# Cross-network recommender tower: first group in three pieces, three product buffers, delayed sums, a masked block-diagonal x

### Which function is being tuned?

```python
def cross(inputs, f0, f1, f2):
    x0 = xk = inputs                      # (512, 39, 16)
    outs = []
    for W in (f0, f1, f2):
        b, f, d = x0.shape
        g = xk.shape[1]
        z = jnp.einsum('bfd,bgd->bfgd', x0, xk).reshape(b, f * g, d)
        cur = jnp.einsum('bpd,pm->bmd', z, W)
        outs.append(cur)
        xk = cur
    return jnp.sum(jnp.concatenate(outs, axis=1), axis=-1)

e = jnp.stack([tbl_0[ids[:, 0]], ..., tbl_38[ids[:, 38]]], axis=1)
h = jnp.concatenate([cross(e, f0, f1, f2), dense_ctx], axis=1)
h = jnp.maximum(h @ W_top1 + b_top1, 0.0)
h = jnp.maximum(h @ W_top2 + b_top2, 0.0)
y = h @ W_top3
```

### Which lines change?

The first group goes through gather, layer 0 and the split in pieces of 1, 1 and 2 tiles in place of 2 and 2. There are three buffers `prod` in place of two; the last join of a tile is made one or two tiles later (`join_early`), and `contract_d` and its store run two tiles behind, at the seventh step of a tile in place of its end. The block-diagonal x of the first group is made by VectorE with a mask (`first_samples_apart`); later groups keep the transfers. `s_sb` has one buffer in place of two. The second half of the layer-1 weights (parts 2 and 3) is loaded by ScalarE's queue behind the first piece's transfers, where part 2 was loaded at the start and part 3 by SyncE's queue. The places of the woven work are set anew.

```diff
-HB = GB // 2
-HC = GC // 2
-HSLOTS = (HB + COPIES - 1) // COPIES
+
+FIRST = [(0, 1), (1, 2), (2, GT)]
+FSLOTS = [((hi - lo) * TB + COPIES - 1) // COPIES for lo, hi in FIRST]
...
+NPROD = 3
...
-L2_AT, Z2_AFTER = 14, 8
-H1_AT, H1_AFTER = 17, 10
-H2_AT, H2_AFTER = 24, 14
-Y_AT, Y_AFTER = 31, 19
-
-HALF_Z_AFTER = (1, 2, 3, 4)
-HALF_R_AT, HALF_R_OUT_AFTER = 9, 6
-HALF_L0_AT = (8, 10, 11, 12, 13, 14, 15)
-HALF_CHI_AFTER, HALF_CLO_AFTER = 9, 6
-Z_AFTER_0 = (9, 10, 11, 12)
-R_AT_0, R_OUT_AFTER_0 = 23, 14
-L0_AT_0 = (27, 29, 30, 32, 33, 35, 36)
-CHI_AFTER_0, CLO_AFTER_0, SUM_AFTER_0 = 21, 14, 15
+L2_AT, Z2_AFTER = 18, 10
+H1_AT, H1_AFTER = 19, 11
+H2_AT, H2_AFTER = 22, 13
+Y_AT, Y_AFTER = 24, 14
+
+S_AT, S_OUT_AFTER = 6, 4
+
+FIRST_R_AT, FIRST_R_OUT_AFTER = (None, 1, 11), (None, 0, 6)
+FIRST_Z_AFTER = (None, (0, 0, 0, 0), (4, 4, 5, 5))
+FIRST_L0_AT = (None, (3, 4, 4, 5, 5, 6, 6), (12, 13, 13, 15, 15, 16, 16))
+FIRST_CHI_AFTER, FIRST_CLO_AFTER = (None, 3, 9), (None, 2, 6)
+APART_AFTER = (7, 8, 9, 10)
+W1_LAST_AFTER = 0
+Z_AFTER_0 = (11, 12, 13, 14)
+R_AT_0, R_OUT_AFTER_0 = 30, 18
+L0_AT_0 = (32, 33, 34, 35, 36, 37, 38)
+CHI_AFTER_0, CLO_AFTER_0, SUM_AFTER_0 = 22, 15, 15
 W1_PARTS = [(0, 10), (10, 20), (20, 30), (30, 39)]
-WARM = (14, 8, 14)
+WARM = (6, 8, 12)
...
+def join_place(t):
+
+    return (t + 2, 0) if t < 2 * GT else (t + 1, 0)
...
-            order.append(("S", t - 1))
-    return {x: i for i, x in enumerate(order + [("S", NT - 1)])}
+            if t >= 2 and at % NQ == S_AT:
+                order.append(("S", t - 2))
+    return {x: i for i, x in enumerate(order + [("S", NT - 2), ("S", NT - 1)])}
...
-        s_sb = sb("s_sb", [P, 2, F1, P])
-        w1_stage = s_sb[:, :, :, :].rearrange("p a f b -> p (a f b)")[:, 0:NF * H]
-        prod = sb("prod", [P, 2, NSLOT, H])
+        s_sb = sb("s_sb", [P, F1, P])
+        w1_stage = s_sb[:, :, :].rearrange("p f b -> p (f b)")[:, 0:NF * H]
+        prod = sb("prod", [P, NPROD, NSLOT, H])
...
-            for h in range(2):
-                if h:
-                    for c, (j0, j1) in enumerate(PAIRS):
-                        sp.wait_ge(half_b_in[0][c], (j1 - j0) * 16)
-                    w1_load(sp, 3)
-                lo, hi = h * HC, (h + 1) * HC
-                sp.wait_ge(half_gathered[h], HSLOTS * 16)
-                for i in range(COPIES):
-                    n = min(HSLOTS, HB - HSLOTS * i) * D
-                    sp.dma_start(x_place(0, lo + i * HSLOTS * D, n),
-                                 gathered_rows(0, i, h * HSLOTS * D, n)).then_inc(half_out[h], 16)
-                sp.wait_ge(half_out[h], COPIES * 16)
-                if h:
-                    sp.dma_start(a3[:, 0, lo:hi], x_first(0, lo, hi)).then_inc(half_a3_in[h], 16)
+            sp.dma_start(own[:, :], apart).then_inc(const_in, 16)
+            sp.dma_start(idx_raw[:, :, slots(0).stop:], ids).then_inc(rest_in, 16)
+            for i, (lo, hi) in enumerate(FIRST):
+                cols, m = slice(lo * P, hi * P), FSLOTS[i]
+                sp.wait_ge(first_gathered[i], m * 16)
+                for k in range(COPIES):
+                    n = min(m, (hi - lo) * TB - m * k) * D
+                    sp.dma_start(x_place(0, lo * P + k * m * D, n),
+                                 gathered_rows(0, k, sum(FSLOTS[:i]) * D, n)).then_inc(first_out[i], 16)
+                sp.wait_ge(first_out[i], COPIES * 16)
+                if i:
+                    sp.dma_start(a3[:, 0, cols], x_first(0, lo * P, hi * P)).then_inc(first_a3_in[i], 16)
                 for c, (j0, j1) in enumerate(PAIRS):
                     for j in range(j0, j1):
-                        if h or j % 2 == 0:
-                            sp.dma_start(z[:, 0, j, lo:hi],
-                                         x_dram[0, COPIES * j:COPIES * j + KP, lo:hi]).then_inc(half_b_in[h][c], 16)
+                        if i or j % 2 == 0:
+                            sp.dma_start(z[:, 0, j, cols],
+                                         x_dram[0, COPIES * j:COPIES * j + KP, cols]).then_inc(first_b_in[i][c], 16)
             sp.wait_ge(xbd_zero, 1)
-            samples_apart(0)
...
-                    act.wait_ge(xbd_in[g % 2], g // 2 * TB * 16)
+                if g == 2:
+                    act.wait_ge(first_apart, GT)
+                elif g > 2:
+                    act.wait_ge(xbd_in[g % 2], nth(g - 2) * TB * 16)
...
-            for i in (0, 1, 2):
+            for i in (0, 1):
                 w1_load(act, i)
-            for i in (0, 1, 2):
+            for i in (0, 1):
                 w1hi_out(i)
-            act.wait_ge(half_out[0], COPIES * 16)
-            act.dma_start(a3[:, 0, 0:HC], x_first(0, 0, HC)).then_inc(half_a3_in[0], 16)
+            cols = slice(0, FIRST[0][1] * P)
+            act.wait_ge(first_out[0], COPIES * 16)
+            act.dma_start(a3[:, 0, cols], x_first(0, 0, cols.stop)).then_inc(first_a3_in[0], 16)
             for c, (lo, hi) in enumerate(PAIRS):
                 for j in range(lo, hi):
                     if j % 2:
-                        act.dma_start(z[:, 0, j, 0:HC], x_dram[0, COPIES * j:COPIES * j + KP, 0:HC]).then_inc(half_b_in[0][c], 16)
-            r_half_out(0)
+                        act.dma_start(z[:, 0, j, cols], x_dram[0, COPIES * j:COPIES * j + KP, cols]).then_inc(first_b_in[0][c], 16)
+            for i in (2, 3):
+                w1_load(act, i)
+            first_r_out(0)
             chi_out(0, 0)
-            w1hi_out(3)
+            w1hi_out(2)
             act.wait_ge(w0_done, 1)
             for t in range(NT):
                 g, n = divmod(t, GT)
                 turn = g // TG - 1 if g % TG == 0 and g else None
-                if t >= 2:
-                    act.wait_ge(cur1_done, t - 1)
+                if t >= NPROD:
+                    act.wait_ge(cur1_done, t - NPROD + 1)
...
+                    if t >= 2 and k == S_OUT_AFTER:
+                        s_out(t - 2)
...
-                if t:
-                    s_out(t - 1)
+            s_out(NT - 2)
...
+            def first_products(i, c):
+                (lo, hi), (j0, j1) = FIRST[i], PAIRS[c]
+                cols = slice(lo * P, hi * P)
                 if c == 0:
-                    dve.wait_ge(half_a3_in[h], 16)
-                dve.wait_ge(half_b_in[h][c], (hi - lo) * 16)
-                nc.vector.tensor_tensor(z[:, 0, lo:hi, cols], z[:, 0, lo:hi, cols],
-                                        a3[:, 0, cols].rearrange("p (o c) -> p o c", o=1).broadcast_to([KP, hi - lo, HC]),
+                    dve.wait_ge(first_a3_in[i], 16)
+                dve.wait_ge(first_b_in[i][c], (j1 - j0) * 16)
+                nc.vector.tensor_tensor(z[:, 0, j0:j1, cols], z[:, 0, j0:j1, cols],
+                                        a3[:, 0, cols].rearrange("p (o c) -> p o c", o=1).broadcast_to([KP, j1 - j0, (hi - lo) * P]),
                                         ALU.mult).then_inc(z_done, 1)
+
+            def first_samples_apart(n):
+
+                if n == 0:
+                    dve.wait_ge(const_in, 32)
+                dve.wait_ge(aux_out, AUX["R", 0, next(i for i, (lo, hi) in enumerate(FIRST) if lo <= n < hi)] + 1)
+                nc.vector.tensor_tensor(xbd[:, 0, n, :, :], xr[:, 0, n:n + 1, :].broadcast_to([P, TB, F1]),
+                                        own[:, :].rearrange("p (b o) -> p b o", o=1).broadcast_to([P, TB, F1]),
+                                        ALU.mult).then_inc(first_apart, 1)
...
+            def join_early(t):
+
+                v = prod[:, t % NPROD, :, :]
                 dve.wait_ge(dve_step, t * 2 + 2)
                 dve.wait_ge(pool_step, t * 3 + 2)
                 nc.vector.tensor_tensor(v[:, 0:4, :], v[:, 0:4, :], v[:, 12:16, :], ALU.add).then_inc(joined, 1)
...
-            nc.vector.memset(xbd[:, :, :, :, :], 0.0).then_inc(xbd_zero, 1)
+            nc.vector.memset(xbd[:, 1, :, :, :], 0.0).then_inc(xbd_zero, 1)
...
             w1lo_out(1)
+            for c in range(len(PAIRS)):
+                first_products(0, c)
+            clo_out(0, 0)
             w1lo_out(2)
-            for c in range(len(PAIRS)):
-                half_products(0, c)
-            clo_out(0, 0)
-            w1lo_out(3)
             for t in range(NT):
                 g, n = divmod(t, GT)
                 for k in range(len(DVE_Q)):
                     fused(t, k)
                     at = n * len(DVE_Q) + k
                     if g == 0:
-                        for c in range(len(PAIRS)):
-                            if at == HALF_Z_AFTER[c]:
-                                half_products(1, c)
-                        if at == HALF_CLO_AFTER:
-                            clo_out(0, 1)
-                            sum_cur0(0)
+                        for i in range(1, len(FIRST)):
+                            for c in range(len(PAIRS)):
+                                if at == FIRST_Z_AFTER[i][c]:
+                                    first_products(i, c)
```

(160 more changed lines are left out.)

18 lines of the change are left out of this document (6 added, 12 removed).

### Where does the old version spend its time?

One profiled execution on the slowest core, in us unless ns is written; L12 is line 12 of the kernel. 1 busy time (PEld: TensorE's weight loads), 2 busy tenths in 40 slices (PEclk: granted clock), 3 DMA queues, 4 the chain that ended last, 5 costly groups with the idle time before them and its releaser, 6 DMA issues.

```text
span 671.8 us, 10383 instructions
## 1 busy us (share of the span) xinstructions
PE 652.2 (97%) x2906; PEld 499.1 (74%) x2906; DVE 512.8 (76%) x1330; ACT 460.8 (69%) x1604; POOL 461.5 (69%) x437
## 2 busy tenths in 40 slices
PE   4899999999999999999999999999999999999998
PEld 3576768677797777768688686867779777777877
DVE  4389888889836788888883689888984678888880
ACT  3275869687745777869583595968774577786971
POOL 6788797978754587878783469797865468644540
PEclk9899999999999999999999999999999999999999
DMA  7528824050310321414140040504032032130000
GB/s 188 138 66 236 228 45 138 9 137 11 102 45 3 100 48 48 99 23 124 20 127 7 20 122 8 140 8 137 12 96 52 2 99 49 48 98 0 1 0 1
DMA packets 45967, 47.64 MB, mean 71 GB/s; under 512 B 17686, under 2 KB 30213, under 8 KB 45782
## 3 DMA queue, kind: packets, MB, share of 16 engines
q1 hardware_dynamic: 39279, 43.15, 23.1%
q0 software_dynamic: 5664, 1.38, 2.6%
q10 hardware_dynamic: 967, 2.46, 1.3%
HBM read 40.40 MB, written 5.24 MB: 68 GB/s over the span
## 4 chain that ended last, share of the span: by engine, by line
PE 93%; DMA 3%; SPq 1%; ACT 1%; POOL 1%; DVE 1%; issue 1%; ACTq 0%
PE ring L625 21%; PE ring L626 21%; PE ring L627 21%; PE cur_ps L664 14%; PE aux L683 5%; PE aux L677 5%; PE aux L695 2%; PE aux L643 1%; PE aux L700 1%; DMA eg<-tables,idx 1%; POOL eg L327 1%; PE cur_ps L652 1%; SPq L257 1%; DMA x_by_field<-eg 1%; DMA z<-x_by_field 1%
## 5 line engine op out<-in xcount | busy, mean ns | idle before, releaser
L373 ACT ACTIVATE prod<-ring,xr 128x128 f32<-128x128 f32 x1472 | 413.7, 375 | 128.5 <-PE ring L627 119.1
L522 DVE SCALAR_TENSOR_TENSOR prod<-ring,xr,prod 128x128 f32<-128x128 f32 x1024 | 285.9, 343 | 108.6 <-PE ring L627 87.8
L625 PE MATMUL ring<-w1hi,chi 128*128 128x512 f32 (+1 forms) x640 | 304.5, 476 | 0.9 <-DVE clo L508 0.9
L626 PE MATMUL ring<-w1lo,chi 128*128 128x512 f32 (+1 forms) x640 | 249.6, 390 | 0.0
L627 PE MATMUL ring<-w1hi,clo 128*128 128x512 f32 (+1 forms) x640 | 249.6, 390 | 0.0
L327 POOL DMA_INDIRECT eg<-tables,idx x177 | 191.5, 1082 | 48.9 <-issue 48.1
L625 PEld LDWEIGHTS ring<-w1hi,chi 128*128 128x128 f32 x640 | 120.5, 188 | 49.6 <-issue 22.1
L626 PEld LDWEIGHTS ring<-w1lo,chi 128*128 128x128 f32 x640 | 121.0, 189 | 47.6 <-issue 21.6
L627 PEld LDWEIGHTS ring<-w1hi,clo 128*128 128x128 f32 x640 | 120.3, 188 | 25.9
L336 POOL TENSOR_TENSOR prod<-prod 128x512 f32<-128x512 f32 x64 | 94.5, 1477 | 51.6 <-DVE prod L522 51.5
L339 POOL TENSOR_TENSOR prod<-prod 128x512 f32<-128x512 f32 x64 | 88.2, 1379 | 43.0 <-DVE prod L522 39.2
(11 more groups left out here) (65 smaller groups left out, 238.1 us busy)
## 6 DMA issues: line engine op xcount, KB each, us to landing
z<-x_by_field SPq DMA_DIRECT2D x105, 240.0 KB, 5.2
a<-x_by_field SPq DMA_DIRECT2D x15, 240.0 KB
x_by_field<-eg SPq DMA_DIRECT2D x30, 110.0 KB
eg<-tables,idx POOLq DMA_INDIRECT x177, 2.6
w_sb<-w SPq DMA_DIRECT2D x1, 2496.0 KB, 9.9
xbd<-xr SPq DMA_DIRECT2D x128, 10.0 KB
s_sb<-w ACTq DMA_DIRECT2D x3, 640.0 KB, 10.5
x_by_field<-eg SPq DMA_DIRECT2D x15, 100.0 KB
```

Of the source, the lines that this page charges most:

```text
L373: ins = nc.scalar.activation(prod[:, t % 2, FQ * k + i, :], bank(t, q)[:, i * H:(i + 1) * H], ACT.Copy, scale=xr[:, g % 2, n, f:f + 1])
L522: ins = nc.vector.scalar_tensor_tensor(out=v, in0=bank(t, q)[:, i * H:(i + 1) * H], scalar=xr[:, g % 2, n, f:f + 1], in1=v, op0=ALU.mult, ...
L625: nc.tensor.matmul(o, chi[:, g % 2, c], w1hi[:, w], start=True, stop=False)
L626: nc.tensor.matmul(o, chi[:, g % 2, c], w1lo[:, w], start=False, stop=False)
```

### How fast was the old version?

| | before |
|---|---|
| median of 3 runs, us | 672.98 (672.52 to 673.59) |
| profiled execution, us | 673.57 |
| its span, us | 671.8 |
| TensorE matmul (PE) busy, us | 652.2 (97%) |
| VectorE (DVE) busy, us | 512.8 (76%) |
| ScalarE (ACT) busy, us | 460.8 (69%) |
| GpSimd (POOL) busy, us | 461.5 (69%) |
| PE busy in the 190 us from 110 to 300 | 189.94 |
| PE busy in the 24 us from 26 to 50 | 22.48 |
| PE busy in the 20 us from 50 to 70 | 18.70 |

### Did it help?

Slower: a run takes 3.1% more time than it did.

The change makes the kernel slower: 694.38 us (690.62 to 697.62, 6 runs) against 673.06 us (672.52 to 674.09), a ratio of 1.0312 with the interval 1.0275 to 1.0350. The profiled execution took 694.54 us, its span is 692.6 us.

The account below looks back on a forecast made before the run. The prediction took TensorE to set the pace from the first layer-1 matmul on, so only the start, first-group stalls and turns could move. It summed 6.9 - 3 - 2 + 2 + 0.5, about 4 us less: 668.8 us, between 664.5 and 673.0.

Parts of the forecast that it names:

- The start: Ahead of the first layer-1 matmul, at 30.10 us: fewer gather slots, narrower transfers and matmuls start layer 1 6.9 us earlier.
- No steady wait to remove, so later sums cost nothing: TensorE, busy throughout 110 to 300 us: third product buffer and later sums have no steady wait to remove; no term.
- Three us lost in the first group: First group: third set of 14 layer-0 matmuls adds 3 us, new stalls 2 us, old stalls gone 2 us.
- Weights late, VectorE behind: First group: VectorE falls behind, late weights stall the first tile by 6 us, giving 675 us; slower overall had chance 0.11.
- Turns, 0.5 us better: At a turn: three TensorE waits of some 1.2 us go, layer 2 waits about 1 us for its store; net gain 0.5 us.

### Why was the prediction wrong?

It forecast 668.8 us and faster; 694.4 us were measured. The main cause of the slowdown, in one sentence: the last join of the first eight tiles was put two tiles late in VectorE's order, GpSimd stood idle behind it, and the gathers of the next groups stood behind GpSimd's wait. With that join one tile earlier and nothing else changed, the kernel takes 682.9 us, so 11.5 of the 21.3 us are shown to be its price. In the kernel with the first group in two halves, that join and the gathers of group 2 put back together take 693.3 us to 678.9.

Point by point:

- *The start.* The prediction put the first layer-1 matmul at 23.3 us, 6.9 us earlier: 3.9 from three gathers fewer, 1 from narrower transfers and products, 2 from narrower matmuls of layer 0. It came at 22.91 us, so the sum was right, but in part by luck. The write-out of the first piece began only 2.4 us earlier (13.33 us against 15.73), since its last gather took 6.63 us to land in place of 5.15; transfers and products saved 2.1 us, and the matmuls 2.45 (2.09 us in place of 4.54). About 1.7 us of the last is the clock and not the width: in the profiled execution before the change the mean granted clock in those 4.54 us was 0.62, in the 2.09 us after it 1.00.
- *No steady wait to remove, so later sums cost nothing.* TensorE hardly waited there before the change, so the first half was right. The second was never worked out: the later sums have no term in the forecast's sum, and this is the step that failed. The prediction asked whether a third buffer removes a wait of TensorE, and not who stands behind the moved join. GpSimd works in order: early sums, gathers, last sums. In the changed kernel it waited 13.52 us for the join of tile 0, group 2 was written out at 81.4 us in place of 70.6, and TensorE lost 10.7 us in tiles 4 to 10; with the join one tile earlier the wait was 7.24 us, the write-out came at 76.6, and 1.15 us were lost there. The change had also taken four gathers out of the place ahead of that wait; with them put back and the join still late the kernel took 690.3 us. The Trainium skill, page "PSUM — Partial Sum Buffer", section "Engine vs sequencer instructions", says that the queues of ScalarE, VectorE and GpSimdE are strictly first in, first out; the trace agrees, since no gather passes the waiting sum in those 13.52 us.
- *Three us lost in the first group: 3 for a further set of layer-0 matmuls, 2 of new stalls, less 2 of old ones.* The stalls were mis-sized: 11.9 us went between the first layer-1 matmul of tile 0 and that of tile 4. A set of 14 narrow layer-0 matmuls took 2.09 us, less than the 3 allowed; but TensorE was idle for 8.5 us of this stretch, against 1.9 before. The second piece needs a round trip to DRAM and back of its own, so TensorE waited 2.44 us for its rows in the second step of tile 0; pair products late on VectorE made it wait 2.0 us for layer 0 of the pieces and as much for that of group 1; 1.2 us more were for the sum of tile 0, which is the late join again. Behind two of these waits the granted clock fell to 1.2 GHz for 3.4 us, some 1.7 us of work each. With the join and the gathers put right, the kernel with three pieces took 685.4 us and the one with two halves 678.9: the pieces, with the weight loads and places set for them, cost 6.5 us, where the prediction had them gain. The clock has a large part in that: 10.2 us at 1.2 GHz in the profiled execution with pieces, none with halves. While the late join holds up GpSimd the pieces cost next to nothing more (694.4 us with, 693.3 without), since the same time is then lost a group later.
- *Weights late, VectorE behind.* This was the way to a slower kernel that the prediction named, at 675 us. No wait of TensorE in the trace ends on the second half of the weights, but these 1.2 MB were loaded just when the second piece went out, and its write-out took 4.21 us, the first piece's 1.86; whether the one slows the other was not tried. VectorE's order did matter, not through the first group alone: in the steady part the join stands ahead of a pair product that TensorE waits for, 0.3 us in a group as a rule and up to 1.0. With the products first, in the kernel with halves and the earlier join, the time went from 678.9 to 674.05 us.
- *Turns, 0.5 us better.* Wrong in the sign. The prediction read 1.2 us of ScalarE in the chain of waits as a wait of TensorE. In those 1.2 us, from 205.9 to 207.1, TensorE was busy for 1.14 (the row below, PE first) with two steps of layer 1; the chain names what ended last, not who was idle. So there was nothing to gain, and the new place of layer 2 costs three waits of 0.9 us for the store, close to the 1 us foreseen for each.

```profile
205.90:207.10 1.20, 1.14 (x6) 0.72 (x4) 0.55 (x3) 1.17 (x5) 0.98 (x1) 1.00 0.12 6
```

With halves, the earlier join, the old gather places and the products first, what is left of the change (mask, three product buffers, later sums, one buffer of sums) is level with the kernel before: 674.05 us, 1.0008 (0.9996 to 1.0020). Level is a balance here: in the profiled executions the four tiles 16 to 19, with a turn in them, take 51.91 us in place of 51.03, while the twelve tiles 20 to 31, with no turn, take 107.46 in place of 108.25. So what is left has a small gain in the steady part too; which of its pieces gives that was not tried. The three prices (11.5, 6.5 and 4.9 us) are not a plain sum, because the waits hide each other, as the pieces under the late join show. Why VectorE's products of the pieces come late, by their transfers or by the order on VectorE, was not tried apart.

### What carries over to other kernels?

When an operation is moved later on one engine, follow the engine that waits for it, and list what stands behind that wait in its order: here a join of 0.68 us, placed two tiles late, held up gathers whose rows were needed some 30 us later. A link in the chain of waits is idle time only where the engine's own timeline shows a gap. An earlier start in smaller pieces pays only if the next piece's data is there in time; a wait of 2 us for it can also cost TensorE's clock, here some 1.7 us of work where it did.

### What did the runs show of the hardware?

A VectorE addition of two SBUF tiles is held up by a GpSimd addition. The first part of the join (128x512) in the kernel after, beside GpSimd's timeline at the same times:

```profile
301.11 1.77 DVE L565 TENSOR_TENSOR prod<-prod 128x512 f32<-128x512 f32 x1
...
312.18 0.69 DVE L565 TENSOR_TENSOR prod<-prod 128x512 f32<-128x512 f32 x1
```

```profile
300.19 2.15 POOL L349 TENSOR_TENSOR prod<-prod 128x512 f32<-128x512 f32 x1
...
312.31 1.43 POOL L337 DMA_INDIRECT eg<-tables,idx  x1 [0.18 <-issue]
```

It takes 1.77 us beside GpSimd's addition, and 0.69 us beside a gather. Of the 64 such parts, the 23 that lie mostly on that addition take 1.57 us on average, the 29 on a gather 0.69. On average over all, it rose from 737 ns before the change to 1011 ns; before, 4 of the 64 lay mostly on such an addition. The Trainium skill, page "SBUF — State Buffer", section "SBUF: two separate sides", says that a VectorE instruction with two SBUF inputs and a GpSimd one that reads SBUF take a shared pair of ports in turn, each for a whole instruction; the two durations agree with that.

The granted clock fell from 2.4 to 1.2 GHz behind single waits of TensorE of 1.44 to 3.13 us, though not behind each: with the halves alone put back, waits of 1.25, 1.99 and 3.07 us left it at 2.4, and one of 3.13 did not. With the join alone put one tile earlier it fell at 23.2 us, where the waits just before were of 0.90 and 0.69 us, and stayed at 1.2 GHz for 10.24 us. So in these runs the length of a wait does not tell by itself whether the clock falls.
